# Split queries and keys of attention transposed by a DMA in place of TensorE, with new instruction orders and banks

## The diff under test

The sixteen transposes of an item on TensorE and the two copies from PSUM are gone. In their place SyncE starts one transposing DMA per item from `stack` to `qkT`, whose layout is turned so that queries and keys of an item lie side by side. The query scores wait for that DMA, and so does the next writer of the stack. The two banks that the transposes used are free for others; banks, the waits for them, and the order of stages on all five engines are new. The last `fc1` chunk, 64 columns wide, is computed as two column tiles, one for each item of the pair, and the last `fc2` chunk as two row tiles, one per item, each item with a bank of its own. The bias of `fc2` is now added by a bf16 matmul of ones with its three bf16 parts, from wider rows of `ws`. `gate2` becomes two instructions.

```diff
-HT_BANK = 6, 3
+HT_BANK = 7, 4
...
-S_BANK = (3, 7, 4, 6), (5, 7, 3, 4)
-K_BANK = (3, 6, 7, 4), (5, 3, 2, 7)
-T2_BANK, W_BANK = 4, 2
-F_BANK = 2, 5, 2
-KT_DVE = (0,)
+S_BANK = (5, 2, 4, 6), (1, 5, 3, 6)
+K_BANK = (6, 3, 7, 4), (5, 3, 2, 7)
+W_FIRST = 0
+T2_BANK = 6
+W_BANK = (2, 5)
+F_BANK = 7, 4, 5
...
-        qkT = sb("qkT", [P, 2, QT_BUFS, H // 2, T], BF16)
+        qkT = sb("qkT", [P, QT_BUFS, 2, H // 2, T], BF16)
...
+            def stack_rows(b):
+
+                if not is_batch(b):
+                    return
+                par = b % 2
+                sp.wait_ge(slots1, b + 1)
+                sp.wait_ge(x2_rdy, b + 1)
+                sp.wait_ge(x3q_rdy, b + 1)
+                sp.wait_ge(x3k_rdy, b + 1)
+                ge(sp, st_pe[1], b + 1 - QT_BUFS)
+                sp.dma_start(qkT[:, b % QT_BUFS].rearrange("p k i t -> p (k i) t"),
+                             stack[:, par].rearrange("p h w -> p (h w)"), transpose=True).then_inc(qkT_in[par], 16)
...
             for t in range(NP + 10):
+                maxima_rows(2 * t - 5)
+                stack_rows(2 * t - 3)
                 maxima_rows(2 * t - 4)
-                maxima_rows(2 * t - 3)
+                stack_rows(2 * t - 2)
                 first_loads(t)
...
-            def tq(b):
...
-                for i in range(H // 2):
-                    tr = pe.transpose(bank_b[TQ_BANK[par]][:, i * P:(i + 1) * P], stack[:, par, 2 * i:2 * i + 2, :],
-                                      idb[:])
-                tr.then_inc(tq_pe, 1)
-
-            def tk(b):
...
             def query_scores(b, h):
...
-                pe.wait_ge(qT_sb, b + 1)
-                has_kT(pe, b)
+                pe.wait_ge(qkT_in[par], 16 * (b // 2 + 1))
                 (s01_after, s23_after)[h](b)
...
-                pe.matmul(dst, wa[:, w, cols], h2A[:, par, :], start=True, stop=False)
-                pe.matmul(dst, ws[:, w, cols], h2B[:, par, :], start=False, stop=True).then_inc(fc1_pe[c], 1)
+                if c < FC - 1:
...
+                    return
+                cols = slice(FC1 + c * P, FC1 + FF)
+                for weights, of, first in ((wa, h2A, True), (ws, h2B, False)):
+                    for u in range(2):
+                        mm = pe.matmul(bank[F_BANK[2]][FL * u:FL * (u + 1), 0:T], weights[:, w, cols],
+                                       of[:, par, u * T:(u + 1) * T], start=first, stop=not first,
+                                       tile_position=(0, FL * u))
+                mm.then_inc(fc1_pe[c], 1)
...
+                dst = bank[W_BANK[u]][:, 0:C]
+                if 0 in chunks:
+                    (w_after if u == W_FIRST else wB_after)(p)
+                    pe.matmul(dst, busy[0:KS, 0:P], ws[:, w, B2:B2 + C], start=True, stop=False)
+                pe.wait_ge(gelu_rdy[chunks[0] // 2], p + 1)
                 for c in chunks:
...
+                    pe.matmul(dst, gT[:, par, c, u * T:(u + 1) * T], w2[:, w, c, :], start=False, stop=False)
+
+            def fc2_last(p):
...
+                pe.wait_ge(gelu_rdy[2], p + 1)
+                for u in range(2):
+                    r = slice(FL * u, FL * (u + 1))
+                    mm = pe.matmul(bank[W_BANK[u]][:, 0:C], gT[r, par, FC - 1, 0:T], w2[r, w, FC - 1, :],
+                                   start=False, stop=True)
+                mm.then_inc(fc2_pe, 1)
...
             def first_part(b):
...
-                ge(act, tq_pe, b - 1)
-                ge(act, tk_pe, b - 1)
+                ge(act, qkT_in[par], 16 * (b // 2))
                 act.copy(stack[:, par, :, 0:D], heads(src)).then_inc(x1_rdy, 1)
...
-            def query_stack(b):
-
-                if is_batch(b):
-                    dve.wait_ge(tq_pe, b + 1)
-                    ge(dve, st_pe[1], b + 1 - QT_BUFS)
-                    dve.tensor_copy(qT[:, b % QT_BUFS], bank[TQ_BANK[b % 2]][:].bitcast(BF16)).then_inc(qT_sb, 1)
-
-            def key_stack(b):
...
```

More of the change, by code:

```diff
@@ L38 @@
 QKV, FC1, PROJ, ADA = 0, 3 * C, 3 * C + FF, 4 * C + FF
-SCOLS = FC1 + FC * P
+B2 = FC1 + FF
+SCOLS = B2 + C
 WCOLS = ADA
@@ L61 @@
 WA_AT = 23
-HT_BANK = 6, 3
+HT_BANK = 7, 4
 QKV_BANK = 1, 0
[L64 to L70, removed]
-S_BANK = (3, 7, 4, 6), (5, 7, 3, 4)
-K_BANK = (3, 6, 7, 4), (5, 3, 2, 7)
-T2_BANK, W_BANK = 4, 2
-F_BANK = 2, 5, 2
-KT_DVE = (0,)
+MT_BANK = 2, 3
+AV_BANK = 7, 4
+OB_BANK = 0, 5
+OT_BANK = 3, 6
+PJ_BANK = 4, 6
+S_BANK = (5, 2, 4, 6), (1, 5, 3, 6)
[4 more added lines that the diff above has]
+F_BANK = 7, 4, 5
 def build(nc, x_in, cT, wcat, wlast, masks, wproj, w2cat, aff, qkaff, ident, out):
@@ L187, in build @@
         q_step = [sem(f"q_step{i}") for i in range(2)]
-        x1_rdy, rem_rdy, x2_rdy, x3q_rdy, x3k_rdy, slots1, tq_pe, tk_pe, qT_sb, kT_dve, kT_act = sems(
-            "x1_rdy", "rem_rdy", "x2_rdy", "x3q_rdy", "x3k_rdy", "slots1", "tq_pe", "tk_pe", "qT_sb",
-            "kT_dve", "kT_act")
+        x1_rdy, rem_rdy, x2_rdy, x3q_rdy, x3k_rdy, slots1 = sems(
+            "x1_rdy", "rem_rdy", "x2_rdy", "x3q_rdy", "x3k_rdy", "slots1")
+        qkT_in = [sem(f"qkT_in{i}") for i in range(2)]
         s_pe = [sem(f"s_pe{i}") for i in range(2)]
@@ L239, in heads @@
             return ap.rearrange("p (h d) -> p h d", d=D)
[L241 to L252, removed]
         def has_hs(eng, b):
@@ L344, in maxima_rows @@
                 for half in range(2):
-                    sp.dma_start(qkT[HW * half + MROW:HW * half + MROW + 3, 0, b % QT_BUFS],
+                    sp.dma_start(qkT[HW * half + MROW:HW * half + MROW + 3, b % QT_BUFS, 0],
                                  mT[24 * half:24 * half + 24, par, :]).then_inc(m_rows[par], 16)
@@ L496, in hT_after @@
                 if b % 2 == 0:
-                    after((k1_read, b - 4), (pj_read, b - 6), (mT_read, b - 4), (av_read, b - 5),
-                          (s3_read, b - 4), (tk_read, b - 4), (hT_read, b - 2))
-                else:
-                    after((k0_read, b - 5), (s2_read, b - 4), (tq_read, b - 4), (s0_read, b - 5),
-                          (k1_read, b - 6), (hT_read, b - 2))
+                    after((f0_read, b // 2 - 5), (k3_read, b - 5), (av_read, b - 6), (k2_read, b - 6),
+                          (hT_read, b - 2))
+                else:
+                    after((k3_read, b - 5), (pj_read, b - 7), (f1_read, b // 2 - 5), (av_read, b - 6),
+                          (s2_read, b - 5), (hT_read, b - 2))
@@ L503, in qkv_after @@
             def qkv_after(b):
                 if b % 2 == 0:
-                    after((av_read, b - 4), (qkv_read, b - 2))
+                    after((s0_read, b - 3), (qkv_read, b - 2))
                 else:
[L507 to L523, removed]
+                    after((ob_read, b - 5), (qkv_read, b - 2))
             def s01_after(b):
@@ L526, in s01_after @@
                 if b % 2 == 0:
[L527 to L530, removed]
-                else:
[L532 to L535, removed]
+                    after((k0_read, b - 1), (wB_read, b // 2 - 4), (s1_read, b - 1), (f2_read, b // 2 - 4),
+                          (ob_read, b - 3), (s0_read, b - 2))
@@ L537, in s23_after @@
+                    after((k2_read, b - 1), (w_read, b // 2 - 4), (mT_read, b - 2), (s1_read, b - 2))
+                else:
+                    after((qkv_read, b + 1), (s0_read, b - 2))
+                    after((f2_read, b // 2 - 3), (ob_read, b - 2), (s0_read, b - 1), (k0_read, b - 2),
+                          (wB_read, b // 2 - 4), (s1_read, b - 2))
             def s23_after(b):
                 if b % 2 == 0:
-                    after((ob_read, b - 2), (k3_read, b - 2), (s3_read, b - 1), (tk_read, b - 1),
-                          (T2_read, b // 2 - 4), (s2_read, b - 2))
@@ L541, in s23_after @@
-                    after((tk_read, b), (hT_read, b + 2), (k1_read, b - 2), (pj_read, b - 4), (mT_read, b - 2),
-                          (av_read, b - 3), (s3_read, b - 2))
+                    after((hT_read, b + 3), (k3_read, b - 2), (pj_read, b - 4), (f1_read, b // 2 - 4),
+                          (av_read, b - 3), (s2_read, b - 2))
+                    after((pj_read, b - 3), (oT_read, b - 3), (k0_read, b - 2), (s3_read, b - 1),
+                          (T2_read, b // 2 - 4), (s3_read, b - 2))
@@ L543, in s23_after @@
                 else:
-                    after((tq_read, b), (s0_read, b - 1), (k1_read, b - 2), (hT_read, b + 2), (k0_read, b - 3),
+                    after((oT_read, b - 3), (k1_read, b - 2), (mT_read, b - 2), (k1_read, b - 3),
                           (s2_read, b - 2))
-                    after((tk_read, b), (T2_read, b // 2 - 3), (s2_read, b - 1), (ob_read, b - 3),
-                          (k3_read, b - 3), (s3_read, b - 2))
+                    after((T2_read, b // 2 - 3), (s3_read, b - 1), (pj_read, b - 4), (oT_read, b - 4),
+                          (k0_read, b - 3), (s3_read, b - 2))
@@ L557, in k01_after @@
             def k01_after(b):
                 if b % 2 == 0:
```

(246 more changed lines are left out.)

123 lines of the change are left out of this document (44 added, 79 removed).

## What the kernel has to compute

```python
def block(x, c, ...):
    mod = silu(c) @ w_ada + b_ada
    sh1, sc1, g1, sh2, sc2, g2 = split(mod, 6)
    xn = norm(x) * (1 + sc1) + sh1
    q, k, v = (xn @ w_qkv + b_qkv)          # 16 heads of 9; q and k normed per head in blocks 1 and 3
    attn = softmax(einsum('bqhd,bkhd->bhqk', q, k) * 9 ** -0.5)
    o = einsum('bhqk,bkhd->bqhd', attn, v)
    x = x + g1 * (o @ w_proj + b_proj)
    xn2 = norm(x) * (1 + sc2) + sh2
    return x + g2 * (gelu(xn2 @ w1 + b1) @ w2 + b2)
```

## The kernel as it stood

| what | before |
|---|---|
| median of three runs | 646.15 us (645.62 to 646.55) |
| the profiled execution's own time | 648.77 us |
| its span in the trace | 647.0 us |
| TensorE matmul busy | 596.0 us (92%) |
| TensorE weight load busy | 438.8 us (68%) |
| VectorE busy | 532.3 us (82%) |
| ScalarE busy | 488.3 us (75%) |
| GpSimd busy | 404.7 us (63%) |
| chain of waits that ended last | TensorE 65%, VectorE 16%, issue 7%, GpSimd 6%, DMA 3% |
| moved by DMA | 41.95 MB, queue of SyncE 20.1% of 16 engines |

### One profiled run, no edit

One profiled execution on the slowest core, in us unless ns is written; L12 is line 12 of the kernel. 1 busy time (PEld: TensorE's weight loads), 2 busy tenths in 40 slices (PEclk: granted clock), 3 DMA queues, 4 the chain that ended last, 5 costly groups with the idle time before them and its releaser, 6 DMA issues.

```text
span 647.0 us, 22112 instructions
## 1 busy us (share of the span) xinstructions
PE 596.0 (92%) x7327; PEld 438.8 (68%) x7328; DVE 532.3 (82%) x1559; ACT 488.3 (75%) x1143; POOL 404.7 (63%) x1100
## 2 busy tenths in 40 slices
PE   6668779999999989999999999999999999999876
PEld 1235557777777766777777777777777777777665
DVE  2565888888999999989789898888999999988631
ACT  1134558788899888979877778787899999988763
POOL 3332455456666777665666665555788899996441
PEclk7756999999999999989999999999999999999999
DMA  8923112122222222212112211312211221000000
GB/s 250 287 74 121 58 30 53 52 69 86 59 59 59 58 59 79 72 59 58 59 59 59 58 59 42 102 40 58 60 57 60 57 60 31 4 13 6 12 29 27
DMA packets 29444, 41.95 MB, mean 65 GB/s; under 512 B 5514, under 2 KB 27146, under 8 KB 29334
## 3 DMA queue, kind: packets, MB, share of 16 engines
q1 hardware_dynamic: 27510, 38.35, 20.1%
q10 hardware_dynamic: 1824, 2.19, 1.1%
HBM read 38.34 MB, written 1.40 MB: 61 GB/s over the span
## 4 chain that ended last, share of the span: by engine, by line
PE 65%; DVE 16%; issue 7%; POOL 6%; DMA 3%; ACT 1%; SPq 1%; DVEq 0%; POOLq 0%; ACTq 0%
PE bank L807 10%; PE bank L738 9%; PE bank L821 8%; PE bank L655 7%; PE bank L698 5%; DVE mx L1328 4%; PE bank L682 4%; PE bank L721 4%; PE bank L668 3%; PE bank L808 3%; DVE qkT L1320 2%; DVE qkT L1313 2%; PE bank L775 2%; PE bank L774 2%; PE bank L751 2%
## 5 line engine op out<-in xcount | busy, mean ns | idle before, releaser
L965 ACT ACTIVATE e<-bank 128x512 f32<-128x512 f32 x256 | 138.5, 597 | 49.6 <-PE bank L721 49.2
L1328 DVE TENSOR_REDUCE mx<-bank 128x4 f32<-128x512 f32 x256 | 167.3, 680 | 8.6 <-PE bank L698 6.4
L821 PE MATMUL bank<-w,gT 128*128 128x144 f32 (+1 forms) x640 | 106.2, 299 | 0.9 <-ACT gT L1017 0.9
L807 PE MATMUL bank<-h2A,wa 128*128 128x256 f32 x320 | 97.0, 395 | 1.6 <-ACT h2A L991 1.6
L1608 POOL TENSOR_TENSOR m<-mx,zeros 128x16 bf16<-128x16 f32 x64 | 16.0, 249 | 123.5 <-DVE mx L1328 123.4
L821 PEld LDWEIGHTS bank<-w,gT 128*128 128x128 f32 (+1 forms) x640 | 85.0, 190 | 8.3 <-ACT gT L1017 1.9
L738 PE MATMUL bank<-e,v 128*32 128x128 f32 x2048 | 84.6, 284 | 1.2 <-DVE mx L1328 0.6
L1593 POOL TENSOR_TENSOR stack<-rem,stack 128x144 bf16<-128x144 f32 x128 | 66.5, 520 | 16.0 <-ACT stack L944 16.0
L738 PEld LDWEIGHTS bank<-e,v 128*32 128x32 f32 x2048 | 49.2, 111 | 28.5 <-issue 21.5
L655 PE MATMUL bank<-wa,hA 128*128 128x432 f32 x128 | 64.2, 585 | 0.5 <-ACT hB L901 0.3
L698 PE MATMUL bank<-qkT 60*128 60x128 bf16 x1024 | 46.8, 221 | 14.4 <-DVE qkT L1313 12.9
(11 more groups left out here) (150 smaller groups left out, 1472.8 us busy)
## 6 DMA issues: line engine op xcount, KB each, us to landing
mod<-mod_scratch SPq DMA_DIRECT2D x60, 432.0 KB, 4.6
wa<-in_wcat SPq DMA_DIRECT2D x4, 576.0 KB, 6.0
qkT<-mT SPq DMA_DIRECT2D x128, 6.0 KB
mod<-in_wcat SPq DMA_DIRECT2D x4, 432.0 KB, 6.5
mod<-mod_scratch ACTq DMA_DIRECT2D x4, 432.0 KB, 5.6
ws_raw<-in_wlast SPq DMA_DIRECT2D x4, 414.6 KB
w<-in_w2cat SPq DMA_DIRECT2D x4, 360.0 KB, 6.7
out_x<-x SPq DMA_DIRECT2D x8, 144.0 KB, 1.9
```

The lines of the kernel that those rows point to most:

```text
L807: pe.matmul(dst, wa[:, w, cols], h2A[:, par, :], start=True, stop=False)
L821: mm = pe.matmul(bank[W_BANK][:, u * C:(u + 1) * C], gT[0:k, par, c, u * T:(u + 1) * T], w2[0:k, w, c, :], start=(c == 0), stop=(c == FC - 1))
L965: act.activation(e[:, par, g * GRP:(g + 1) * GRP, :], bank[K_BANK[par][g]][:], ACT.Exp, scale=float(D) ** -0.5).then_inc(e_rdy[g], 1)
L1328: dve.tensor_reduce(mx[:, par, g * GRP:(g + 1) * GRP], bank[S_BANK[par][g]][:].rearrange("p (h k) -> p h k", k=T), AX_X, ALU.max).then_inc ...
```

## On the chip

Slower: a run takes 11.9% more time than it did.

The change made the kernel slower: 723.84 us (718.04 to 725.76, four runs) against 646.34 us, a ratio of 1.119 (95% interval 1.114 to 1.124). The trace of the changed kernel spans 724.0 us, that of before 647.0 us.

What follows compares the result with a forecast made beforehand. The prediction took TensorE to bound the stretch where the change acts, busy 203.7 of 208 us from 332 to 540 us. It summed 646 - 73 + 10 = 583 us, with a range of 562 to 618 us.

Steps and rivals of the forecast that it cites:

- 73 us off TensorE: On TensorE: 57.6 us from transposes, 9 us from fc1 and 6 us from fc2 saved, 73 us in all.
- 10 us back for waits: ScalarE, at 173 of 208 us, would stand near 93% of the shorter span, so 10 us return as waits.
- some latency: On the queue shared with the rows of maxima, latency of the 64 DMAs may show: the range's upper part.
- The rival: Transposing DMAs at half the plain rate or slower, 11 us each, busy the queue 704 us; near 720 us; chance about one in eight.
- the 5.5 us estimated in proportion to a plain load: Each 512 KB transposing DMA lands in 5.5 us, scaled from 432 KB in 4.6 us, against 9.1 us per batch.
- The forecast for the transposes: On TensorE, two sets of eight transposes per batch go: 128 sets of 0.45 us, 57.6 us.
- the last MLP chunks: On TensorE, fc1's 0.55 us about halves, 9 us over 32 pairs; fc2 loses 64 records, 10.6 us, 6 us net.
- the bias matmuls: In fc2 on TensorE, 64 short matmuls come in at an estimated 0.06 us each, 4 us.
- the 0.166 us per record: In fc2, 106.2 us over 640 records gives 0.166 us each; 64 records removed save 10.6 us.
- VectorE did not take over: VectorE loses 112 copies of 0.68 us, 76 us, so it doesn't become the bound.

## Review

### Why the prediction was wrong

**The main cause.** The changed kernel is 77 us slower because SyncE's new order issues two loads of 432 KB right ahead of the small DMAs that write an item's split maxima, and behind a transposing DMA. TensorE stood waiting for these rows once in nearly every step, 33 times and 99.5 us in all, and ran at a lower granted clock after most of the long waits. Moving the loads behind the rows, and nothing else, took the changed kernel from 723.8 to 636.6 us, and the wait from 99.5 to 6.0 us. Putting the loads ahead of the rows in the kernel before, with all transposes still on TensorE, took that one from 646 to 720.5 us.

**Which step failed.** The prediction took 73 us off TensorE, gave 10 us back for waits, and named the queue that the transposes share with the rows only as "some latency" in the upper part of its range, 35 us at the most (583 to 618). That term was the wrong one: it measured 99.5 us of waiting, and about 38 us of slower matmuls. The diff showed the order of the queue, and it was not followed through. In the kernel before, one odd item's rows were issued right behind their copy and were still 0.16 us late for the key scores; there was no slack to give. The change put there 2.0 us of issue for a transpose and 1.5 us for two loads, and the bytes of all three in flight. In one step that was followed through the trace the rows were then issued 1.2 us late and landed 3.6 us after the issue, in place of 1.9, and TensorE waited 2.77 us. Near the end, where only one load stood ahead of them, they landed in 2.0 and 2.3 us, and the waits were 0.84 and 1.05 us.

The sum can be closed from the runs. Without the wait for rows and with short transposes the kernel took 614.7 us: 61.5 us of TensorE's work gone in place of 73, and 27 us more idle time in place of 10 (78 against 51). The full transposes add some 22 us to that, and the loads ahead of the rows 87 us.

**The rival had the right time and the wrong reason.** The other side was priced at near 720 us, by transposing DMAs of 11 us each that fill the queue. They landed in 4.4 us (median), less than the 5.5 us estimated in proportion to a plain load. That the two times agree is a coincidence. The DMA engines were not full as a whole (busy 46% from 332 to 540 us), but 91% in a stretch in which TensorE waited: what was issued right ahead of the rows cost the time. The Trainium skill (Advanced Engine Details and Errata, X-Bar Transpose (TRN2)) says that transposing DMAs are as fast as regular ones. The trace agrees: 512 KB in 4.4 us, beside 432 KB of a plain load in 5.0 us (a load that broadcasts rows to all partitions, so not the same pattern).

**The transpose is not innocent either.** With one tile of sixteen transposed and the order of the change, the kernel took 655.4 us and waited 53.2 us for the rows; with that and the loads moved, 614.7 us. So the two delays work together: taking out the full transpose alone leaves half of the wait for the rows, and moving the loads alone leaves 6.0 us of it and a new wait for the transposes, which then stand behind the loads. With the loads moved and the full transpose the kernel took 636.6 us, so the full transpose still costs some 22 us against a short one; 16 us of that are longer waits for the transposes (29.2 against 13.1 us).

**The sum of TensorE's work was too large by 11.5 us.** With the wait for rows nearly gone, TensorE lost 61.5 us of busy time, not 73. The forecast for the transposes, 128 sets of 0.45 us or 57.6 us, fits this total. That for the last MLP chunks does not. Side by side the fc1 chunk takes 0.43 us (from 422.24 to 422.67), in place of 0.55, where half was forecast. The two halves of the last fc2 chunk take 0.45 us (429.24 to 429.69) and the bias matmuls 0.13 us more, as forecast for them. Before, two such chunks were four records of about 0.12 us each (six in a row took 0.74 us, from 377.52 to 378.26), an estimate of 0.49 us: fc2 saved nothing. In all that is about 1 us for 32 pairs, and 15 were forecast; the 0.166 us per record in the forecast was busy time, which counts the end of each run of records too (0.90 us for those six, though the next work starts after 0.74). The lines in TensorE's timeline, first of the kernel before, then of the changed one:

```profile
377.52 0.90 PE L821 MATMUL bank<-w,gT 128*128 128x144 f32 x6
378.26 0.27 PE L637 MATMUL bank<-idf,hs 128*128 128x128 f32 x1
```

```profile
422.24 0.44 PE L769 MATMUL bank<-h2A,wa 128*64 128x128 f32 x4
422.51 0.23 PE L769 MATMUL bank<-h2B,ws 99*64 99x128 bf16 x2
422.67 0.33 PE L621 MATMUL bank<-idf,hs 128*128 128x128 f32 x1
...
423.43 0.23 PE L782 MATMUL bank<-ws,busy 99*128 99x144 bf16 x1
423.50 0.70 PE L785 MATMUL bank<-w,gT 128*128 128x144 f32 x4
...
429.24 0.52 PE L795 MATMUL bank<-w,gT 64*128 64x144 f32 x4
429.69 0.51 PE L729 MATMUL bank<-wa,otA 128*128 128x144 f32 x2
```

**What was right.** VectorE did not take over (532.3 to 477.4 us busy). With short transposes and the loads moved, the new orders and banks gave 614.7 us, so they were not what made the kernel slower.

**What stays open.** The kernel with short transposes and the loads moved is still idle 78 us of its 612.9, where the one before was idle 51; some 23 us of it are waits for DMAs, and the rest was not followed up. It computes scores from stale queries and keys, so its time shows what the waits cost, and it is not a usable kernel. Rows issued from another queue were measured in the kernel before only (698.3 us with the loads ahead, against 720.5 us from SyncE's queue); the same for the changed kernel gave no time.

### What to carry to other kernels

When work moves from a compute engine to a DMA, follow every small DMA that something waits for through its queue: what is issued ahead of it, how long each issue holds the queue, and what is in flight when it starts. Loads that are needed a step later belong behind the DMA that is needed now, and a changed order of a queue is priced by the slack of the tightest wait, which the trace before shows, not by the queue's mean load. A wait on a full engine costs a second time where the granted clock falls after it.

### What the runs showed of the hardware

- A DMA of 6 KB lands in 1.9 us in the kernel before, where it is issued ahead of the loads. In the chain of the changed kernel it lands in 2.0 to 2.6 us behind one load of 432 KB, in 3.0 to 4.3 us behind two, and in 5.1 to 6.0 us behind more. A transpose stands ahead of the loads in all of these. Another issuing queue did not shorten the landing: from ScalarE's queue, with two loads on SyncE's, it took 3.8 to 4.6 us in the chain. The Trainium skill (Trainium Kernel Development and Optimization, Key Constraints) says that DMAs of all queues run on the same 16 engines, and that issuing from several saves only the issue time. The trace agrees: the wait fell from 74.6 to 23.7 us by the earlier issue, and the landing stayed long.
- Issuing is not free: one small row DMA holds SyncE's queue 0.7 us (median), a transpose of sixteen tiles of 128x128 bf16 2.0 us, one of a single tile 1.1 us, and one behind a load of weights held it 7.0 us.
- Two column tiles side by side saved 0.12 us of 0.55, and two row tiles about 0.04 us of an estimated 0.49, where half was expected of each.
